# Signed depthwise 3x3 convolution after a group norm: three instead of four pieces of a right side wait in their own buffer, ten instead of nine groups of bands are held, and flags have five buffers instead of four

## The chip, the cores and the metric

The kernel runs on one core of a Trainium2 chip. The metric is the device time of one execution in microseconds (us). The kernel before takes 1262.59 us, the median of 3 runs (1261.47 to 1268.63).

## What is computed

The input x has 16 images of 112 x 112 positions and 256 channels in float32. The output is x plus a depthwise 3x3 convolution of the signs of the group-normed x with the signs of the taps. A group is 8 neighbouring channels, and there are 32 of them.

```python
def _gn(v, G=32, eps=1e-5):
    g = v.reshape(B_, H_, W_, G, C_ // G)
    m = jnp.mean(g, axis=(1, 2, 4), keepdims=True)
    s = jnp.var(g, axis=(1, 2, 4), keepdims=True)
    return ((g - m) / jnp.sqrt(s + eps)).reshape(v.shape)
xq = ste_sign(x); kq = ste_sign(kernel)           # +1 where >= 0, else -1
out = conv_general_dilated(xq, rhs, (1, 1), 'SAME', feature_group_count=C)
x = x + _L0_conv_ref(_gn(x), L0_conv_kernel)
```

The sign of a normed value only asks whether the value is at or above its group's mean, so the kernel needs the sums of the groups, a comparison, and the convolution.

## The kernel before

**Staging.** Rows of an image lie on the partitions. An image is cut into a left and a right side of 56 columns; a side is 14 pieces of 4 columns and all channels. A load of a piece brings 512 KB, a store of one writes 448 KB. Three slots hold one side each, and sides go round them: the right side of image i+1 lands in the slot of the left side of image i, and the left side of image i+2 in that of the right side of image i. A side is worked on in its place (the result is added to x in the slot) and then stored from it.

**The waiting buffer.** The first AHEAD pieces of the next right side can't land in their slot before the left side there is done. They land in a buffer of their own, `waiting`, and ScalarE copies them into the slot later (L390). The other pieces are loaded into the slot piece by piece as its stores come home. SyncE issues all transfers, in one order written by hand:

```python
def turn_left(i):
    sp.wait_ge(added, STEPS * i + JOINT_END)
    for k in range(AHEAD, PIECES + STORE_LEAD):
        if k < PIECES:
            store(i, 0, k)
        n = k - STORE_LEAD
        if i + 1 < IMAGES and n >= AHEAD:
            sp.wait_ge(stored[0][n], 16 * (i + 1))   # and stored[0][n + 1]
            load(i + 1, 1, n)
    for k in range(AHEAD):
        store(i, 0, k)
```

`load_ahead` (the waiting pieces of the next image) stands ahead of `turn_left`; `turn_right` follows it and begins with a wait for the image's last add.

**Sums.** ScalarE sums each of the 32 groups in three parts (L366): the left side in its slot, the waiting pieces, the rest of the right side. The last part needs all right pieces. TensorE makes means of the sums in six batches (L425), the first two of one pair of groups each; VectorE's flags of a batch wait for its means.

**Steps.** A step is a pair of groups (16 channels) on one side. An image has 32: 15 on the left, 2 joint steps (one group each, both sides), 15 on the right in reverse order. In a step VectorE compares (`flag`, L559, or `joint_flag`, L546), TensorE multiplies flags with bands (`conv`, L452, 48 products, or L461 in a joint step), and VectorE adds the result to x (`add`, L584, or `joint_add`, L574 to L577). In this text flag n, products n and add n are those of step n, and "the turn" is the stretch from the last add of an image (add 31) to the first flag of the next one. Results go through 3 PSUM buffers, so that products of step n wait for add n-3. The list `BEHIND` says for each step up to which flag VectorE goes before it makes the step's add.

**Bands.** TensorE's weights are bands of the taps, 2704 bytes a partition for each group. GpSimd builds a group in one instruction (L334). HELD groups fit into the room. The last ones of a side are still there when the next side begins, in reverse order; the others, BUILDS = GROUPS - HELD a side, are built anew. A build waits until the products that use the group under it are done.

Of the kernel before, what the change touches and what calls it, by code (L numbers as in the profile page):

```python
# [26 lines left out]

STORE_LEAD = 5

AHEAD = 4  # L30
AHEAD_COLS = AHEAD * CW
PAIR = 2
PAIRS = GROUPS // PAIR
# [5 lines left out]
APART = PAIRS - JOINT  # L39
# [3 lines left out]
PARTS = 3  # L43
SUMS = PARTS * GROUPS

HELD = 9
BUILDS = GROUPS - HELD


# [4 lines left out]


LEAD = 3
BEHIND = (1, 3, 5, *range(6, APART + PAIR), *[APART + PAIR - 1],
          *[n for k in range(1, JOINT) for n in [APART + PAIR * (k + 1) - 1] * PAIR],
          JOINT_END - 1, JOINT_END,
          *[min(JOINT_END + k, STEPS - 1) for k in (2, 4, *range(5, APART + LEAD))])  # L60
FLAG_BUFS = 4
FLAG_BYTES = PC * (SW + 1)
CONV_BUFS = 3
MATS = TAPS * GC
# [12 lines left out]
def conv_preact(nc: bass.Bass, x: bass.AP, kern: bass.AP, out: bass.AP):  # L77
# [6 lines left out]
    with ExitStack() as ctx:  # L84
# [10 lines left out]
        waiting = sb("waiting", [FULL, AHEAD_COLS, C], F32)  # L95
        bands = sb("bands", [ROWS, HELD * GROUP_BYTES], FP8)
        pattern = sb("pattern", [ROWS, GROUPS, MATS, PERIOD], FP8)
# [48 lines left out]
        in_word = scratch[:, TAPS + 6, 0:H // WORD]  # L146
        band_words = bands[:, :].bitcast(U32).rearrange("p (g n) -> p g n", g=HELD)
        band_ints = bands[:, :].bitcast(I32).rearrange("p (g n) -> p g n", g=HELD)
        pattern_ints = pattern[:, :, :, :].rearrange("p g m b -> p g (m b)").bitcast(I32)
# [31 lines left out]
        def _(sp):  # L181
# [4 lines left out]
            def load(i, side, k):  # L186
                rows = LOAD_ROWS if i < IMAGES - 1 else H
                cols, at = piece(side, k)
                if side == 1 and k < AHEAD:
                    landing, landed = waiting[0:rows, k * CW:(k + 1) * CW, :], waiting_loaded  # L190
# [16 lines left out]
            def load_ahead(i):  # L207
                sp.wait_ge(moved, i)
                for k in range(AHEAD):
                    load(i, 1, k)  # L210
# [10 lines that stand above are left out]
                        sp.wait_ge(stored[0][n], 16 * (i + 1))  # L221
                        if n + 1 < PIECES:
                            sp.wait_ge(stored[0][n + 1], 16 * (i + 1))
# [3 lines that stand above are left out]
# [45 lines left out]
        def _(pool):  # L272
# [52 lines left out]
            def build(g):  # L325


                dst = band_ints[:, g % HELD, 0:MATS * H // 4].rearrange(
                    "p (m a b) -> p m a b", m=MATS, b=PW)
# [292 lines left out]
```

## Time and profile before

| what | us |
|---|---|
| median of 3 runs | 1262.59 |
| the profiled execution, device time | 1270.06 |
| its span in the profile | 1268.3 |
| VectorE busy | 1057.5 |
| GpSimd busy | 984.0 |
| TensorE products busy | 891.3 |
| ScalarE busy | 744.2 |

The profiled execution is 7.5 us above the median of the runs, and lies 1.8 us longer than its span. Busy times of engines overlap with one another and with the transfers. A wait of an engine is put down to what ended it.

### The profile page before, as it was taken

To read this page: it belongs to the slowest core of one execution; us is meant where nothing else is said; L and a number is where in the kernel's file an instruction comes from. 1 tells how busy PE (TensorE), PEld (TensorE's weight loads), DVE (VectorE), ACT (ScalarE), POOL (GpSimd) and SP (SyncE) were. 2 spreads that over 40 slices of the span, in tenths; PEclk is the share of its full clock that TensorE was granted. 3 is DMA by queue.
4 is the path that set the end of the run, shared out by engine and by line. 5 is a ranking of instruction groups with operands and counts; after the bars stand their busy time and mean duration, and the time that the engine had idled before them with its cause. 6 is when DMAs were issued, how large, how long until landed. Compare 5 with 4: busy or idle time off the path is not lost.

```text
span 1268.3 us, 55641 instructions
## 1 busy us (share of the span) xinstructions
PE 891.3 (70%) x24208; PEld 861.3 (68%) x24208; DVE 1057.5 (83%) x1042; ACT 744.2 (59%) x3109; POOL 984.0 (78%) x780
## 2 busy tenths in 40 slices
PE   1377868677677777768676776767767687677773
PEld 0367768677676777768676776767667686676762
DVE  3398988989799887889989898997878978789794
ACT  5992385592838559084673828567382865718600
POOL 8297986878698786888968788886768868689594
PEclk9998978879889888887979898897878968888797
DMA  9839999999999998999999999999999999899949
GB/s 375 325 120 371 378 393 332 391 358 409 378 368 374 359 396 320 390 376 339 395 358 403 358 399 380 347 391 354 379 335 371 371 353 363 330 322 324 311 144 266
DMA packets 134903, 444.03 MB, mean 350 GB/s; under 512 B 14819, under 2 KB 29155, under 8 KB 134662
## 3 DMA queue, kind: packets, MB, share of 16 engines
q1 hardware_dynamic: 134662, 440.47, 94.0%
q8 instruction: 193, 3.16, 0.9%
q14 instruction: 48, 0.39, 0.1%
HBM read 234.89 MB, written 205.52 MB: 347 GB/s over the span
## 4 chain that ended last, share of the span: by engine, by line
PE 43%; POOL 19%; issue 16%; DMA 9%; DVE 7%; SPq 3%; ACT 3%; POOLq 0%; DVEq 0%; ACTq 0%
PE conv L452 38%; POOL bands L334 19%; DMA out_dram<-slots 5%; DVE flags L559 4%; DMA slots<-x_dram 4%; PE conv L461 2%; PE averages L425 2%; ACT slots L366 2%; SPq L203 2%; SPq L194 1%; DVE slots L584 1%; ACT waiting L366 1%; DVE slots L574 1%; DVE slots L577 0%; DVE slots L576 0%
## 5 line engine op out<-in xcount | busy, mean ns | idle before, releaser
L334 POOL TENSOR_TENSOR bands<-pattern,word_mask 124x672 int32<-124x672 int32 x745 | 966.4, 1337 | 238.6 <-PE conv L452 160.0
L452 PE MATMUL conv<-flags,bands 124*128 124x56 fp8e4 (+1 forms) x23040 | 797.6, 199 | 294.9 <-issue 217.9
L452 PEld LDWEIGHTS conv<-flags,bands 124*128 124x128 fp8e4 x23040 | 773.8, 104 | 318.8 <-issue 317.1
L366 ACT ACTIVATE slots<-slots 112x320 f32<-112x320 f32 (+1 forms) x1024 | 518.9, 509 | 442.2 <-DMA slots<-x_dram 442.2
L584 DVE TENSOR_TENSOR slots<-slots,conv 112x896 f32<-112x896 f32 x480 | 519.6, 1084 | 135.5 <-PE conv L452 133.2
L559 DVE TENSOR_TENSOR flags<-slots,averages 112x912 fp8e4<-112x912 f32 x480 | 521.2, 1099 | 40.6 <-PE averages L425 40.4
L366 ACT ACTIVATION_READ_ACCUMULATOR slots<-slots 112x1 f32 x1024 | 192.2, 188 | 0.0
L366 ACT ACTIVATE waiting<-waiting 112x128 f32<-112x128 f32 x512 | 149.8, 294 | 0.5
L425 PE MATMUL averages<-sums,averager 112*112 112x2 f32 (+4 forms) x384 | 65.2, 278 | 45.3 <-POOL sums L339 33.1
L366 ACT ACTIVATION_READ_ACCUMULATOR waiting<-waiting 112x1 f32 x512 | 95.8, 187 | 0.0
L425 PEld LDWEIGHTS averages<-sums,averager 112*112 112x112 f32 x384 | 59.3, 227 | 47.1 <-issue 35.1
L390 ACT COPY slots<-waiting 112x4096 f32<-112x4096 f32 x16 | 57.6, 3597 | 0.0
L461 PE MATMUL conv<-joint_flags,bands 124*128 124x111 fp8e4 (+1 forms) x768 | 46.7, 222 | 9.3 <-issue 9.2
L461 PEld LDWEIGHTS conv<-joint_flags,bands 124*128 124x128 fp8e4 x768 | 43.3, 102 | 10.6 <-issue 10.4
L546 DVE TENSOR_TENSOR joint_flags<-slots,averages 112x896 fp8e4<-112x896 f32 x32 | 34.7, 1083 | 0.0
L574 DVE TENSOR_TENSOR slots<-slots,conv 112x896 f32<-112x896 f32 x22 | 23.9, 1085 | 9.0 <-PE conv L461 8.2
L339 POOL TENSOR_TENSOR sums<-sums 112x32 f32<-112x32 f32 x16 | 4.0, 251 | 25.5 <-ACT waiting L366 25.4
L408 PE MATMUL conv<-slots 124*124 124x512 fp8e4 (+1 forms) x16 | 6.2, 540 | 10.6 <-POOL slots L290 9.5
L394 ACT CAST pattern<-conv 124x768 fp8e4<-124x768 f32 x4 | 7.4, 1907 | 9.3 <-PE conv L408 9.3
L408 PEld LDWEIGHTS conv<-slots 124*124 124x124 fp8e4 x16 | 2.6, 210 | 13.6 <-POOL slots L290 9.5
L526 DVE CAST pattern<-conv 124x768 fp8e4<-124x768 f32 x4 | 7.4, 1918 | 4.5 <-PE conv L408 4.5
L576 DVE TENSOR_TENSOR slots<-slots,conv 112x448 f32<-112x448 f32 x10 | 6.2, 618 | 3.2 <-PE conv L461 3.0
(24 smaller groups left out, 32.3 us busy)
## 6 DMA issues: line engine op xcount, KB each, us to landing
out_dram<-slots SPq DMA_DIRECT2D x434, 448.0 KB, 7.6
slots<-x_dram SPq DMA_DIRECT2D x360, 512.0 KB, 7.4
waiting<-x_dram SPq DMA_DIRECT2D x60, 512.0 KB, 8.7
slots<-x_dram SPq DMA_DIRECT2D x24, 448.0 KB, 8.0
out_dram<-slots SPq DMA_DIRECT2D x28, 224.0 KB, 4.0
slots<-x_dram SPq DMA_DIRECT2D x16, 112.0 KB, 5.6
waiting<-x_dram SPq DMA_DIRECT2D x4, 448.0 KB, 13.3
slots<-kern_dram SPq DMA_DIRECT2D x1, 9.0 KB
```

The costliest lines, as they stand in the source:

```text
L194: sp.dma_start(landing, x_rows[i * H:i * H + rows, at, :]).then_inc(landed, 16)
L203: sp.dma_start(out_rows[i * H:(i + 1) * H, at, channels], slots[0:H, slot_of(i, side), cols, channels]).then_inc(stored[side][k], 16)
L334: nc.gpsimd.tensor_tensor(dst, src, msk, ALU.mult).then_inc(bands_ready, 1)
L366: nc.scalar.activation(here, here, ACT.Copy, accum_out=sums[:, part, g:g + 1]).then_inc(sums_ready, 1)
L390: nc.scalar.copy(right[:, 1:1 + AHEAD_COLS, :], waiting[0:H, :, :]).then_inc(moved, 1)
L425: average = nc.tensor.matmul(averages[b % 2][:, these], averager[:, :].to_broadcast([H, H]), sums[:, part, these], start=part == 0, stop=p ...
L452: product = nc.tensor.matmul(sums_to[:, lo:hi], bands[:, at:at + FULL], moving[:, lo + off:hi + off], start=dw == 1, stop=dw == 2)
L461: product = nc.tensor.matmul(sums_to[:, lo:hi], bands[:, at:at + FULL], moving[:, lo + off:hi + off], start=dw == 1, stop=dw == 2)
L546: nc.vector.tensor_tensor(here, src, means_of(q, SW), ALU.is_ge, saturate=False).then_inc(flags_ready, 1)
L559: nc.vector.tensor_tensor(step_flags(s)[0:H].rearrange("p q w c -> p w q c"), src, means_of(q, SW + 1), ALU.is_ge, saturate=False).then_in ...
L574: nc.vector.tensor_tensor(here, here, result, ALU.add).then_inc(added, 1)
L584: nc.vector.tensor_tensor(here, here, result[:, 0:SW, :], ALU.add).then_inc(added, 1)
```

## The change

Three constants and one list change, all at the head of the file; the functions that read them are the same.

```diff
-AHEAD = 4
+AHEAD = 3
-HELD = 9
+HELD = 10
-BEHIND = (1, 3, 5, *range(6, APART + PAIR), *[APART + PAIR - 1],
+BEHIND = (1, 3, 5, 7, *range(8, APART + PAIR), *[APART + PAIR - 1] * 2,
-FLAG_BUFS = 4
+FLAG_BUFS = 5
```

A piece in the waiting buffer takes 4096 bytes a partition. A group of bands takes 2704 and a flag buffer 912, which is 3616 together. APART is 15, PAIR is 2, and JOINT_END is 17.

VectorE's order on the left side, from flag 4 on. The rows name the line and what it writes and reads; `flags` rows are flags, `conv` rows are adds, and the digit behind `averages` is the buffer of means. Before:

```order
L559 TENSOR_TENSOR flags<-slots,averages1 112x57x4x4 x2
L584 TENSOR_TENSOR slots<-slots,conv2 112x56x16
L559 TENSOR_TENSOR flags<-slots,averages1 112x57x4x4
L584 TENSOR_TENSOR slots<-slots,conv0 112x56x16
L559 TENSOR_TENSOR flags<-slots,averages0 112x57x4x4
L584 TENSOR_TENSOR slots<-slots,conv1 112x56x16
L559 TENSOR_TENSOR flags<-slots,averages0 112x57x4x4
L584 TENSOR_TENSOR slots<-slots,conv2 112x56x16
```

And now:

```order
L559 TENSOR_TENSOR flags<-slots,averages1 112x57x4x4 x2
L584 TENSOR_TENSOR slots<-slots,conv2 112x56x16
L559 TENSOR_TENSOR flags<-slots,averages1 112x57x4x4
L559 TENSOR_TENSOR flags<-slots,averages0 112x57x4x4
L584 TENSOR_TENSOR slots<-slots,conv0 112x56x16
L559 TENSOR_TENSOR flags<-slots,averages0 112x57x4x4
L584 TENSOR_TENSOR slots<-slots,conv1 112x56x16
L559 TENSOR_TENSOR flags<-slots,averages0 112x57x4x4
L584 TENSOR_TENSOR slots<-slots,conv2 112x56x16
```

Flag 7, the first that reads the fifth batch of means, now stands ahead of add 3 instead of behind it, and each flag after it on the left is one place earlier too.

VectorE's order at the end of the left side, from flag 14 to the first flag of the right side (flags of the joint steps are the rows of L546, their adds those of L574). Before:

```order
L559 TENSOR_TENSOR flags<-slots,averages1 112x57x4x4
L584 TENSOR_TENSOR slots<-slots,conv2 112x56x16
L546 TENSOR_TENSOR joint_flags<-slots,averages1 112x56x4x4
L584 TENSOR_TENSOR slots<-slots,conv0 112x56x16
L546 TENSOR_TENSOR joint_flags<-slots,averages1 112x56x4x4
L584 TENSOR_TENSOR slots<-slots,conv1 112x56x16
L584 TENSOR_TENSOR slots<-slots,conv2 112x56x16
L574 TENSOR_TENSOR slots<-slots,conv0 112x2x56x8
L559 TENSOR_TENSOR flags<-slots,averages1 112x57x4x4
```

And now:

```order
L559 TENSOR_TENSOR flags<-slots,averages1 112x57x4x4
L584 TENSOR_TENSOR slots<-slots,conv1 112x56x16
L546 TENSOR_TENSOR joint_flags<-slots,averages1 112x56x4x4
L584 TENSOR_TENSOR slots<-slots,conv2 112x56x16
L546 TENSOR_TENSOR joint_flags<-slots,averages1 112x56x4x4
L584 TENSOR_TENSOR slots<-slots,conv0 112x56x16
L584 TENSOR_TENSOR slots<-slots,conv1 112x56x16
L584 TENSOR_TENSOR slots<-slots,conv2 112x56x16
L574 TENSOR_TENSOR slots<-slots,conv0 112x2x56x8
L559 TENSOR_TENSOR flags<-slots,averages1 112x57x4x4
```

The adds that follow one another without a flag between them, 13 to 15 before, are now 12 to 15.

SyncE's order around the end of a left side (loads into slots and into `waiting`, stores from slots). Before:

```order
L194 DMA waiting<-x_dram 128x1024 x4
L203 DMA out_dram<-slots 112x1024 x6
L194 DMA slots<-x_dram 128x1024
L203 DMA out_dram<-slots 112x1024
L194 DMA slots<-x_dram 128x1024
L203 DMA out_dram<-slots 112x1024
L194 DMA slots<-x_dram 128x1024
L203 DMA out_dram<-slots 112x1024
L194 DMA slots<-x_dram 128x1024
L203 DMA out_dram<-slots 112x1024
L194 DMA slots<-x_dram 128x1024 x6
L203 DMA out_dram<-slots 112x1024 x10
```

And now:

```order
L194 DMA waiting<-x_dram 128x1024 x3
L203 DMA out_dram<-slots 112x1024 x6
L194 DMA slots<-x_dram 128x1024
L203 DMA out_dram<-slots 112x1024
L194 DMA slots<-x_dram 128x1024
L203 DMA out_dram<-slots 112x1024
L194 DMA slots<-x_dram 128x1024
L203 DMA out_dram<-slots 112x1024
L194 DMA slots<-x_dram 128x1024
L203 DMA out_dram<-slots 112x1024
L194 DMA slots<-x_dram 128x1024
L203 DMA out_dram<-slots 112x1024
L194 DMA slots<-x_dram 128x1024 x6
L203 DMA out_dram<-slots 112x1024 x9
```

One load has gone from ahead of the first six stores to behind them, and one store from the end (the last row, where the left side's last stores and the right side's first six stand together) to ahead of the last loads.

## Rows read from the trace of the kernel before

**Rows 1.** The page: span, and busy us of each engine (share, instructions).
```profile
span 1268.3 us, 55641 instructions
PE 891.3 (70%) x24208; PEld 861.3 (68%) x24208; DVE 1057.5 (83%) x1042; ACT 744.2 (59%) x3109; POOL 984.0 (78%) x780
```
**Rows 2.** The page, transfers: rate in 40 slices, totals, the share of 16 engines.
```profile
GB/s 375 325 120 371 378 393 332 391 358 409 378 368 374 359 396 320 390 376 339 395 358 403 358 399 380 347 391 354 379 335 371 371 353 363 330 322 324 311 144 266
DMA packets 134903, 444.03 MB, mean 350 GB/s; under 512 B 14819, under 2 KB 29155, under 8 KB 134662
...
q1 hardware_dynamic: 134662, 440.47, 94.0%
```
**Rows 3.** Stretches of images 7 and 8, last five columns: clock, DMA share, rate.
```profile
core 0: us, PE busy (x) PEld busy (x) DVE busy (x) ACT busy (x) POOL busy (x), PEclk, DMA share, GB/s
608.00:643.00 35.00, 23.82 (x724) 23.13 (x724) 30.22 (x31) 27.89 (x129) 29.92 (x24) 0.90 1.02 396
643.00:656.00 13.00, 11.04 (x208) 10.90 (x209) 10.34 (x11) 12.92 (x57) 7.00 (x6) 0.61 0.97 333
656.00:683.00 27.00, 18.66 (x566) 18.19 (x566) 24.90 (x25) 5.17 (x9) 22.86 (x18) 0.94 1.00 386
```
**Rows 4.** The waits: total us, times, longest.
```profile
ACT slots L366 <- DMA slots<-x_dram: 442.2, 30, 31.8
...
PE conv L452 <- issue: 217.9, 125, 4.7
...
DVE slots L584 <- PE conv L452: 133.2, 122, 3.7
...
DVE flags L559 <- PE averages L425: 40.4, 6, 33.3
...
PE conv L452 <- POOL bands L334: 26.2, 30, 3.0
...
PE averages L425 <- ACT slots L366: 10.0, 10, 3.2
```
**Rows 5.** The turn into image 8: ScalarE, then VectorE, then TensorE, in time.
```profile
643.08 0.47 ACT L366 ACTIVATE slots<-slots 112x320 f32<-112x320 f32 x1 [3.06 <-DMA slots<-x_dram]
...
642.33 1.09 DVE L584 TENSOR_TENSOR slots<-slots,conv 112x896 f32<-112x896 f32 x1 [0.38 <-PE conv L452]
644.60 2.20 DVE L559 TENSOR_TENSOR flags<-slots,averages 112x912 fp8e4<-112x912 f32 x2 [1.17 <-PE averages L425]
...
644.14 0.36 PE L425 MATMUL averages<-sums,averager 112*112 112x2 f32 x2 [1.48 <-ACT slots L366]
```
**Rows 6.** The turns into images 1 and 6: first right sum, first flag.
```profile
118.66 0.47 ACT L366 ACTIVATE slots<-slots 112x320 f32<-112x320 f32 x1 [23.31 <-DMA slots<-x_dram]
...
121.02 2.12 DVE L559 TENSOR_TENSOR flags<-slots,averages 112x912 fp8e4<-112x912 f32 x2
...
489.46 0.47 ACT L366 ACTIVATE slots<-slots 112x320 f32<-112x320 f32 x1 [2.75 <-DMA slots<-x_dram]
...
495.41 2.11 DVE L559 TENSOR_TENSOR flags<-slots,averages 112x912 fp8e4<-112x912 f32 x2
```
**Rows 7.** SyncE's issues around the end of the left side of image 7.
```profile
598.48 6.20 SPq L194 DMA_DIRECT2D slots<-x_dram  x6
604.73 2.61 SPq L194 DMA_DIRECT2D waiting<-x_dram  x4
609.04 2.70 SPq L203 DMA_DIRECT2D out_dram<-slots  x6
619.64 0.36 SPq L194 DMA_DIRECT2D slots<-x_dram  x1
...
628.78 7.14 SPq L194 DMA_DIRECT2D slots<-x_dram  x6
```
**Rows 8.** Transfers: KB each and median us from issue to landing.
```profile
out_dram<-slots SPq DMA_DIRECT2D x434, 448.0 KB, 7.6
...
waiting<-x_dram SPq DMA_DIRECT2D x60, 512.0 KB, 8.7
```
**Rows 9.** ScalarE's groups by shape: busy us, mean ns of one.
```profile
L366 ACT ACTIVATE slots<-slots 112x320 f32<-112x320 f32 x512 | 232.0, 455 | 76.2 <-DMA slots<-x_dram 76.2
...
L366 ACT ACTIVATE waiting<-waiting 112x128 f32<-112x128 f32 x512 | 149.8, 294 | 0.5
```
**Rows 10.** Image 8: GpSimd's builds, and the products before the joint steps.
```profile
654.26 24.60 POOL L334 TENSOR_TENSOR bands<-pattern,word_mask 124x672 int32<-124x672 int32 x19 [0.33 <-PE conv L452]
...
676.74 2.84 PE L452 MATMUL conv<-flags,bands 124*128 124x56 fp8e4 x96 [2.99 <-POOL bands L334]
```
**Rows 11.** Image 8, VectorE: two flag and add pairs in line, an add that waited.
```profile
664.40 1.08 DVE L584 TENSOR_TENSOR slots<-slots,conv 112x896 f32<-112x896 f32 x1
665.40 1.10 DVE L559 TENSOR_TENSOR flags<-slots,averages 112x912 fp8e4<-112x912 f32 x1
666.41 1.09 DVE L584 TENSOR_TENSOR slots<-slots,conv 112x896 f32<-112x896 f32 x1
...
678.28 1.09 DVE L584 TENSOR_TENSOR slots<-slots,conv 112x896 f32<-112x896 f32 x1 [1.05 <-PE conv L452]
```

## The prediction, made before the changed kernel ran

> **What bounds the kernel now.** I read the page first. VectorE is busy 83% of the span and GpSimd 78% [rows 1], and the 16 transfer engines are busy 94% of it [rows 2]: three candidates, and a share alone does not choose. Next the slices: the rate of the transfers swings between 320 and 409 GB/s in the middle of the run [rows 2]. Cutting images 7 and 8 at their turns gives the reason. The transfer engines are busy all the time, but they move 386 to 396 GB/s in the body of an image and 333 in the 13 us about the turn [rows 3], where TensorE also shows its lower clock in part (0.61). So neither the bytes nor one engine holds everything; the turns matter.
>
> The waits say what ends last there. ScalarE waits 442.2 us for loads, which costs nothing by itself. But VectorE waits for means six times, 40.4 us in all [rows 4]; the longest, 33.3, is the start of the program, so five of the 15 turns lose 7.1 us together. The same five turns show in TensorE's list: its mean products wait for ScalarE's sums ten times, two a turn, 10.0 us. One such turn is shown [rows 5]: right pieces are there and the first right sum begins at 643.08, means begin at 644.14, the first flag at 644.60, 1.5 us behind the first sum, although the last add had begun at 642.33. An unhindered turn has 1.0 us from add 31 to the next flag.
>
> The other ten turns have slack: the time from the first right sum to the first flag, less those 1.5 us. Two are shown [rows 6]: 118.66 to 121.02, slack 0.9, and 489.46 to 495.41, slack 4.5. Read alike, the ten are 0.9, 3.2, 0.8, 4.5, 1.7, 1.2, 1.2, 3.0, 1.9 and 3.3 (turns into images 1, 2, 3, 6, 7, 10 to 14).
>
> Within an image VectorE's rhythm is a flag and an add in 2.01 us (664.40 to 666.41) [rows 11]. It falls behind when TensorE is late: 133.2 us over 122 waits. TensorE for its part is held 217.9 us in 125 pauses in which nothing that the profile shows is waited for, and 26.2 us in 30 waits for bands [rows 4]. Bands are the smaller cause.
>
> **The change, part by part.**
>
> *Three waiting pieces: the right side lands later.* The issues around the end of a left side decide a turn [rows 7]. The waiting loads are issued until about 607.3, and a waiting load lands a median 8.7 us after its issue [rows 8], so the transfers still have work when the left side ends and its first six stores go out at 609.04. The first slot load follows at 619.64. From there a pair of a store and a load goes every (628.78 - 619.64) / 4 = 2.3 us; then come the last six loads, 7.1 us of issue, and the right side is complete at 643.08 [rows 5]. The change adds one pair to this row of pairs: +2.3 us. It also takes one load of 512 KB from the queue ahead of it; at 396 GB/s [rows 3] that is 1.3 us, which come back if the queue has no gap at 609, and nothing comes back if it has run dry. So the right side lands between 1.0 and 2.3 us later measured from the left side's end. I take 1.5, nearer the full queue, as the waiting loads are fresh when the stores go out. Where the left side ends 3 or 4 us later, the queue has run further down.
>
> The five turns that wait already lose it in full: 5 x 1.5 = 7.5 us. Of the others, those with a slack below 1.5 lose the difference: 0.6 + 0.7 + 0.3 + 0.3 = 1.9. Together **+9.4 us**. With 1.0 it is 5.0 + 0.3 = 5.3; with 2.3 it is 11.5 + 6.1 = 17.6 (1.4, 1.5, 0.6, 1.1, 1.1, 0.4 for the six slacks below 2.3). Shifts add up over the turns, because what follows in an image is measured from its turn.
>
> *Three waiting pieces: ScalarE.* A sum over 320 elements takes 455 ns, one over 128 takes 294 [rows 9]: 0.84 ns an element. The waiting sums (96 elements) take 32 x 32 x 0.84 = 0.86 us less, the last part that much more; the copy of L390 is a quarter shorter. The first image's last part starts behind the waiting sums, not behind a load, so its first flag comes **-0.9 us** earlier. At the later turns ScalarE idles for loads ahead of the last part (3.06 us) [rows 5], and its first two sums there are 0.03 us longer each: nothing.
>
> *Ten groups of bands.* Builds fall from 745 to 10 + 16 x 44 = 714, 31 less of 1.29 us (24.60 / 19) [rows 10]: 40 us of GpSimd's busy time, and one build sooner, 1.3 us, for each band that is needed in a side. Of the end this buys only what TensorE waits for bands and VectorE then waits for TensorE. Bounds: nothing, and 26.2 us [rows 4]. VectorE's share is smaller: bands are 26.2 of the 26.2 + 217.9 us that hold TensorE, a ninth, and a ninth of VectorE's 133.2 us is 14. Part of that is a pause moved from one place to the next (2.99 us of it precede an add that is late by 1.05) [rows 10, 11], and what is won ahead of a turn that waits for its right side is lost there. I take **-4 us**, range 0 to -12. GpSimd's start-up has one build more (1.3 us) and a quarter more to fill in the flags; both lie under VectorE's wait of 33.3 us ahead of the first flag [rows 4].
>
> *Flags one step earlier, a fifth buffer.* The number of VectorE's instructions is the same and add 13 stands at its old place. But adds 3 to 12 each stand one flag, 1.0 us, later, and products of step n wait for add n-3. TensorE may thus start steps 6 to 15 up to 1.0 us later, while adds 12 to 15, now in one run, come at 1.0 us each and ask for results faster than TensorE's 1.4 us a step (96 products, two steps, in 2.84) [rows 10]. Flags themselves are not what TensorE waits for in the body of a side: flag n+3 was made before add n, and add n is asked for anyway. So the lead buys nothing that I can see, and takes a microsecond of TensorE's head start; the pauses [rows 4] then reach VectorE a little more often. Bounds: 0, and 1.0 us in each of 16 images. With ten bands the band of step 14 comes 1.3 us sooner, about when add 11 now ends, so the two edits fit each other. I take **+2 us**.
>
> Flag 7 now needs the fifth batch of means before add 3. TensorE makes it behind the products of step 3, for which add 3 waits too, so the wait is the batch itself, two products of 0.36 us [rows 5] and as many again at most, once an image; I count it within the 2 us.
>
> **Sum.** +9.4 - 0.9 - 4 + 2 = +6.5 us on the profiled execution's 1270.06, so 1276.6 for a like execution. That execution lies 7.5 us above the median; the terms are differences, so I set them on the median: 1262.6 + 6.5 = **1269 us**. A measurement of this kernel tells about 0.5%, 6.3 us, from no change; the forecast lies on that edge, a little on the slower side.
>
> **The rivals.**
>
> *Bytes rule, nothing moves.* The same 440.47 MB go through engines that are 94% busy [rows 2], and the stretches show no idle transfer time [rows 3]. If the rate is set by memory, moving one load behind six stores changes nothing: the pair that is added was going to be paid for in any order, and the turn finds its right side as before. Against it: 396 GB/s in the body and 333 at the turn say that order and latency matter. It gives 1262.6 - 0.9 and a few tenths for bands, 1256 to 1266. The Trainium skill (DMA: Bandwidth & Descriptors, "Where 436 GB/s comes from") says that for transfers between HBM and SBUF the memory side binds, at about 358 GB/s a core. By that figure 440.47 MB need 1230 us, an estimate from the page, and the kernel would be at its bound. The trace does not agree for this one running core: 396 GB/s were held for 35 us [rows 3].
>
> *Bands win.* GpSimd is freed of 40 us, TensorE's 26.2 us of waits for bands go, and the right side was early enough: faster. The place is the end of each side, where the bands come last (676.74) [rows 10]; the price is up to 12 us won. It decides when the right side lands less than 0.5 us later, for then the 5 waiting turns lose 2.5 us at most: 1262.6 + 2.5 - 0.9 - 10 = 1254. For it: GpSimd was last in 30 waits. Against it: 125 pauses of TensorE that bands don't touch.
>
> *The queue runs dry.* If the transfers have no work left when the stores of the left side go out, the whole pair is lost: 17.6 - 0.9 - 2 + 3 = +18, 1280. For it: one waiting load less makes this more likely, above all in images with a late left side. Against it: the busy share of 1.00 and more [rows 3].
>
> **How the numbers follow.** The forecast's mechanism (a later right side, partly paid back) gets 0.42, with its own range of 1263 to 1275; bytes rule 0.20; bands win 0.20; the queue runs dry 0.18. The first two and the last give the upper side, the third the lower. Range 1255 to 1281: below it lie the best cases of the bands, above it a dry queue with the full 1.0 us an image for the flags. Slower by over 0.5% (above 1268.9): about 0.24 of the first case and the last, 0.42. Within: 0.18 of the first, 0.17 of the second, 0.05 of the third, 0.40. Faster (below 1256.3): 0.18.
>
> **What would show each step.** Right sides later: more than five turns in which VectorE waits for means, and over 12 us of it behind the first (now 7.1); a time from the first stores of a left side to the first right sum of 35 us and more where it is 34.0 now (609.04 to 643.08). Bands: TensorE's waits for them below 15 us, GpSimd idle some 40 us more. Flags: VectorE's waits for products at adds 12 to 15 of an image up, or not. Start-up: first flag 0.9 us earlier. The prediction is wrong if the waits for means do not grow (the bytes or the slack hide the shift), or if VectorE's 133.2 us of waits for products fall by more than 8.

## The result: slower, and by more than forecast

| | before | changed |
|---|---|---|
| median of the runs, us | 1262.99 (4 runs, 1261.47 to 1268.63) | 1284.72 (4 runs, 1272.68 to 1286.77) |
| ratio to before | | 1.0144, 95% interval 1.0074 to 1.0214 |
| the profiled execution, us | 1270.06 | 1285.47 |
| its span | 1268.3 | 1283.6 |

The forecast was 1269 in a range of 1255 to 1281, a loss of 6.5 us. On another chip, 12 runs of the changed kernel gave 1.0086 (1.0042 to 1.0131). Both say slower; between them the loss is 11 to 18 us. All ratios are taken from the fast runs alone, those within 1.5% of the fastest of their kernel; over all its runs the medians of this second comparison give 1.0060. Runs also scattered more than I had assumed from three of them: on one of the later chips the kernel before went from 1253 to 1288 us.

The page of the changed kernel, the lines that answer to [rows 1, 2]: span, busy us, and the transfers.

```profile
span 1283.6 us, 55579 instructions
PE 889.5 (69%) x24208; PEld 855.2 (67%) x24208; DVE 1055.3 (82%) x1042; ACT 730.6 (57%) x3109; POOL 944.0 (74%) x749
DMA packets 134903, 444.03 MB, mean 346 GB/s; under 512 B 14819, under 2 KB 29155, under 8 KB 134662
q1 hardware_dynamic: 134662, 440.47, 93.5%
```

GpSimd did 40 us less, as worked out, and the bytes are the same. The waits answer to [rows 4]:

```profile
ACT slots L366 <- DMA slots<-x_dram: 470.3, 30, 27.5
PE conv L452 <- issue: 183.0, 115, 4.2
DVE slots L584 <- PE conv L452: 111.4, 102, 3.8
DVE flags L559 <- PE averages L425: 74.4, 15, 32.3
PE averages L425 <- ACT slots L366: 49.6, 28, 6.3
PE conv L452 <- DVE slots L584: 43.2, 76, 1.5
PE conv L452 <- POOL bands L334: 7.8, 11, 1.8
```

VectorE now waits for means 15 times, once at the start and at 14 of the 15 turns, 42.1 us behind the first wait instead of 7.1. It waits 22 us less for products, TensorE's pauses are 35 us less, and its waits for bands have fallen from 26.2 to 7.8. So bands and products got better, and the turns ate that and more.

A turn and the end of a left side in the changed kernel, image 8 (ScalarE's first right sum, VectorE's last add and first flag, SyncE's issues); they answer to [rows 5, 7, 9]:

```profile
732.84 0.49 ACT L366 ACTIVATE slots<-slots 112x352 f32<-112x352 f32 x1 [7.45 <-DMA slots<-x_dram]
```

```profile
731.83 1.09 DVE L584 TENSOR_TENSOR slots<-slots,conv 112x896 f32<-112x896 f32 x1 [1.15 <-PE conv L452]
734.59 2.12 DVE L559 TENSOR_TENSOR flags<-slots,averages 112x912 fp8e4<-112x912 f32 x2 [1.68 <-PE averages L425]
```

```profile
690.43 1.38 SPq L194 DMA_DIRECT2D waiting<-x_dram  x3
698.56 7.51 SPq L203 DMA_DIRECT2D out_dram<-slots  x6
706.20 1.51 SPq L194 DMA_DIRECT2D slots<-x_dram  x1
...
717.77 8.06 SPq L194 DMA_DIRECT2D slots<-x_dram  x6
```

```profile
L366 ACT ACTIVATE slots<-slots 112x352 f32<-112x352 f32 x512 | 245.7, 482 | 145.0 <-DMA slots<-x_dram 145.0
...
L366 ACT ACTIVATE waiting<-waiting 112x96 f32<-112x96 f32 x512 | 136.1, 268 | 0.5
```

The first right sum comes 1.0 us behind the last add here, and the first flag 1.75 behind that. The waiting loads are out at 691.8, and 6.8 us pass before the first store. At the same place in the kernel before they are out at 680.1, and 5.0 us pass:

```profile
678.26 1.87 SPq L194 DMA_DIRECT2D waiting<-x_dram  x4
685.16 5.66 SPq L203 DMA_DIRECT2D out_dram<-slots  x6
```

In the mean of images 1 to 14 this stretch is 5.1 and 5.0 us in two profiles of the kernel before, and 8.0 and 7.5 in two of the changed one. Pairs go every (717.77 - 706.20) / 5 = 2.3 us, as before.

Where the transfers are idle is seen by cutting two stretches of 6 us from image 5: when its left side ends, and its turn. The last two columns are the transfers' busy share and rate. Image 5 is one of the clearer cases. Before:

```profile
457.00:463.00 6.00, 3.83 (x127) 3.75 (x128) 6.00 (x7) 4.30 (x15) 5.85 (x6) 1.00 1.03 410
492.00:498.00 6.00, 4.50 (x103) 4.45 (x101) 4.20 (x4) 6.00 (x28) 0.00 (x0) 0.78 0.34 109
```

Changed:

```profile
473.00:479.00 6.00, 4.86 (x165) 4.72 (x165) 6.00 (x7) 6.00 (x23) 6.00 (x6) 1.00 0.75 246
506.00:512.00 6.00, 2.03 (x26) 1.89 (x27) 2.12 (x2) 3.96 (x17) 0.00 (x0) 0.61 1.02 414
```

Before, the transfers ran at 410 GB/s through the end of the left side and were done ahead of the turn, which did not wait for them. Now they stand partly idle at the left side's end and run at 414 GB/s through a turn in which VectorE is busy 2.12 of 6 us.

Single images differ much, so here are the means over images 1 to 14 of the transfers' busy share, in a stretch from 4 us before to 2 us after the start of add 16, the last of the left and joint steps, and in one from 1 us before to 5 us after the start of add 31. (The share adds up the times of packets and can pass 1 a little.) The three kernels in the middle move only transfers and are explained below.

| kernel | end of the left side | turn |
|---|---|---|
| before, two profiles | 1.01, 1.02 | 0.79, 0.80 |
| place_only (one load moved) | 0.97 | 0.84 |
| store_only (one store moved) | 0.94 | 0.87 |
| place_and_store (both moved) | 0.76 | 1.00 |
| changed, two profiles | 0.76, 0.82 | 0.96, 0.95 |
| two_waiting (two waiting pieces) | 0.28 | 1.01 |

So the idle time has moved from the turn, where it cost nothing, to the end of the left side, from where the turn then misses it.

### The profile page after: what moved, and what is told of

Its sections match the earlier page's. It is cut to its first block, busy times and chain, and to the rows that moved or that the text cites. A ratio compares the mean times of both kernels' runs of the same rounds, so it can differ in the third digit from the quotient of the medians.

```text
span 1283.6 us, 55579 instructions
## 1 busy us (share of the span) xinstructions
PE 889.5 (69%) x24208; PEld 855.2 (67%) x24208; DVE 1055.3 (82%) x1042; ACT 730.6 (57%) x3109; POOL 944.0 (74%) x749
## 4 chain that ended last, share of the span: by engine, by line
PE 28%; DMA 18%; DVE 18%; SPq 17%; issue 13%; ACT 3%; POOL 2%; DVEq 0%; ACTq 0%
PE conv L452 24%; SPq L203 12%; DVE flags L559 10%; DMA slots<-x_dram 9%; DMA out_dram<-slots 9%; DVE slots L584 6%; SPq L194 5%; ACT slots L366 3%; PE conv L461 2%; POOL bands L334 2%; PE averages L425 2%; DVE slots L574 1%; ACT waiting L366 1%; DVE slots L577 0%; DVE joint_flags L546 0%
## 5 line engine op out<-in xcount | busy, mean ns | idle before, releaser
L334 POOL TENSOR_TENSOR bands<-pattern,word_mask 124x672 int32<-124x672 int32 x714 | 925.9, 1336 | 298.0 <-PE conv L452 191.7
L452 PE MATMUL conv<-flags,bands 124*128 124x56 fp8e4 (+1 forms) x23040 | 788.9, 198 | 271.5 <-issue 183.0
L452 PEld LDWEIGHTS conv<-flags,bands 124*128 124x128 fp8e4 x23040 | 761.7, 103 | 298.8 <-issue 297.8
L366 ACT ACTIVATE slots<-slots 112x352 f32<-112x352 f32 (+1 forms) x1024 | 532.6, 522 | 470.3 <-DMA slots<-x_dram 470.3
L584 DVE TENSOR_TENSOR slots<-slots,conv 112x896 f32<-112x896 f32 x480 | 517.2, 1079 | 112.4 <-PE conv L452 111.4
L366 ACT ACTIVATE waiting<-waiting 112x96 f32<-112x96 f32 x512 | 136.1, 268 | 0.5
L425 PE MATMUL averages<-sums,averager 112*112 112x2 f32 (+4 forms) x384 | 68.6, 281 | 81.8 <-ACT slots L366 49.6
L461 PE MATMUL conv<-joint_flags,bands 124*128 124x111 fp8e4 (+1 forms) x768 | 49.6, 230 | 12.8 <-issue 11.8
L461 PEld LDWEIGHTS conv<-joint_flags,bands 124*128 124x128 fp8e4 x768 | 46.4, 107 | 13.9 <-issue 13.9
L390 ACT COPY slots<-waiting 112x3072 f32<-112x3072 f32 x16 | 43.8, 2739 | 0.0
L546 DVE TENSOR_TENSOR joint_flags<-slots,averages 112x896 fp8e4<-112x896 f32 x32 | 34.5, 1078 | 0.0
L574 DVE TENSOR_TENSOR slots<-slots,conv 112x896 f32<-112x896 f32 x22 | 23.8, 1083 | 12.6 <-PE conv L461 12.2
```

The source lines that it names most:

```text
L334: nc.gpsimd.tensor_tensor(dst, src, msk, ALU.mult).then_inc(bands_ready, 1)
L366: nc.scalar.activation(here, here, ACT.Copy, accum_out=sums[:, part, g:g + 1]).then_inc(sums_ready, 1)
L390: nc.scalar.copy(right[:, 1:1 + AHEAD_COLS, :], waiting[0:H, :, :]).then_inc(moved, 1)
L425: average = nc.tensor.matmul(averages[b % 2][:, these], averager[:, :].to_broadcast([H, H]), sums[:, part, these], start=part == 0, stop=p ...
L452: product = nc.tensor.matmul(sums_to[:, lo:hi], bands[:, at:at + FULL], moving[:, lo + off:hi + off], start=dw == 1, stop=dw == 2)
L461: product = nc.tensor.matmul(sums_to[:, lo:hi], bands[:, at:at + FULL], moving[:, lo + off:hi + off], start=dw == 1, stop=dw == 2)
```

## The experiments

For reading them, I took from each trace the starts of four instructions in every image: first flag, add 16 (the last of the left and joint steps), add 31, and the first right sum of the next image. Means over images 1 to 14, us:

| kernel | first flag to add 16 | add 16 to add 31 | turn | add 16 to first right sum | that to first flag | whole image |
|---|---|---|---|---|---|---|
| before, two profiles | 39.5, 39.5 | 34.8, 34.4 | 1.6, 1.6 | 33.3, 33.0 | 3.0, 3.0 | 75.8, 75.5 |
| changed, two profiles | 40.2, 39.9 | 33.0, 33.1 | 3.6, 3.0 | 34.8, 34.4 | 1.9, 1.8 | 76.9, 76.0 |
| three_only, two | 39.9, 40.6 | 32.7, 32.8 | 3.6, 3.4 | 34.6, 34.5 | 1.7, 1.8 | 76.2, 76.8 |
| three_and_ten, two | 39.7, 39.6 | 33.0, 33.8 | 3.5, 2.7 | 34.7, 34.7 | 1.8, 1.8 | 76.2, 76.1 |
| three_and_lead | 40.3 | 33.2 | 3.6 | 35.1 | 1.7 | 77.1 |
| two_waiting | 40.1 | 32.4 | 6.8 | 37.4 | 1.8 | 79.2 |
| place_only | 39.6 | 34.7 | 1.8 | 34.0 | 2.6 | 76.1 |
| store_only | 39.9 | 33.7 | 2.6 | 34.2 | 2.1 | 76.2 |
| place_and_store | 40.6 | 32.9 | 3.5 | 34.8 | 1.6 | 77.1 |
| before_lead7 | 40.3 | 35.0 | 1.2 | 33.7 | 2.5 | 76.5 |

The columns add up in two ways: left, right and turn; or left, landing and what follows it. Each profile is of one execution, and two executions of one kernel differ by up to 0.8 us in a column (the right half of three_and_ten), so a few tenths of a microsecond tell little. The run lead_only is not in the table: the execution profiled, 1277.08 us, lies 6 us above the median of its runs.

**One part of the change at a time.** First three waiting pieces alone.

```diff
-AHEAD = 4
+AHEAD = 3
```

> Three waiting pieces alone; nine groups of bands, four flag buffers and the old order of flags stay. Theory A, the later right side is most of the loss: ScalarE's first right sum comes 1.5 us later after the left side's last add (33.3 before, 34.8 after), nearly every turn waits for means, and the kernel is 8 to 14 us slower than before. Theory B, the earlier flags are most of the loss: no more than 5 us slower than before. Rival to both, the three edits only hurt together: within 3 us of before.

Measured: ratio 1.0108 (1.0066 to 1.0150), about 14 us slower, with all 15 turns waiting for means. Theory A stands.

Then three pieces with ten groups of bands: the changed kernel without its fifth flag buffer and its new list.

```diff
-AHEAD = 4
+AHEAD = 3
-HELD = 9
+HELD = 10
```

> Three waiting pieces and ten groups of bands; the old order of flags and four flag buffers. Only the fifth flag buffer and the earlier flags are undone from the changed kernel. Theory B: adds 13 to 15 wait less, joint steps end 0.7 to 1.0 us earlier after an image's first flag, and as the right side's landing is measured from there, every turn comes that much earlier: 8 to 12 us faster than the changed kernel. Theory A: the flags cost next to nothing, within 4 us of the changed kernel. On the bands both say the same: a right half 1 to 2 us shorter than with nine groups, given back at the turn, so within 4 us of the run with three waiting pieces alone.

Measured: 1.0066 (1.0031 to 1.0101), 5 us better than three pieces alone. Against the changed kernel's first ratio (1.0144) that looked like a price of 10 us for the earlier flags, as theory B had it; but the two were timed on different chips.

The earlier flags alone:

```diff
-BEHIND = (1, 3, 5, *range(6, APART + PAIR), *[APART + PAIR - 1],
+BEHIND = (1, 3, 5, 7, *range(8, APART + PAIR), *[APART + PAIR - 1] * 2,
-FLAG_BUFS = 4
+FLAG_BUFS = 5
-dynamic_dma_scratch_size=1024
+dynamic_dma_scratch_size=256
```

> Earlier flags and five flag buffers alone, with four waiting pieces and nine groups of bands; the room of 144 bytes that is short comes from the scratch for dynamic transfers of GpSimd (1024 to 256 bytes), which the kernel does not use. Theory B: adds 13 to 15 wait 0.7 us an image longer, 7 to 14 us slower than before. Theory A: 0 to 4 us slower.

Measured: 0.9997 (0.9956 to 1.0039). With four waiting pieces the earlier flags cost nothing that can be told, at most 5 us by the interval, which speaks against theory B.

Then the step once more in the same direction:

```diff
-AHEAD = 3
+AHEAD = 2
```

> The changed kernel with two waiting pieces instead of three. Theory A: the landing of the right side moves by another pair of a store and a load, 1.5 to 2.4 us a turn, and now no turn has any slack to eat up: 22 to 36 us slower than the changed kernel (about 1307 to 1320). Rival, the landing is set by bytes and not by the place of the loads: within 5 us of the changed kernel.

Measured: 1.0445 (1.0407 to 1.0482), by the ratios 38 to 45 us above the changed kernel, so the direction is theory A's and the cost lies above its 22 to 36. The first right sum comes 2.6 to 3.0 us later still and the turn is 6.8 us. This is the run that shows the idle time best. The row is 6 us of image 8 as its left side ends, with a transfer share of 0.11:

```profile
705.00:711.00 6.00, 4.92 (x119) 4.78 (x116) 4.62 (x6) 5.84 (x21) 2.19 (x2) 0.89 0.11 41
711.00:745.00 34.00, 22.65 (x687) 21.41 (x683) 29.02 (x29) 20.34 (x109) 26.53 (x22) 0.93 0.98 363
```

**The same four at three pieces, side by side on one chip.** The parts had been compared over two chips, so I ran them again together: the changed kernel, it without the earlier flags, it without the tenth group (HELD = 9), and three pieces alone.

> The changed kernel again, on the same chip as the three below, so that the flags and the tenth group of bands can be read at three waiting pieces in one comparison. 1.2 to 1.8% slower than before, as in its first runs.

Measured: 1.0086 (1.0042 to 1.0131), below what was expected.

> Three waiting pieces alone, again. 0.8 to 1.3% slower than before. Theory B (flags cost only once the right side is what every turn waits for): 5 to 10 us faster than three pieces with the earlier flags and nine groups of bands.

Measured: 1.0147 (1.0079 to 1.0214), a little above what was expected.

> Three waiting pieces and ten groups of bands with the old order of flags, again. 0.4 to 1.0% slower than before. Theory B: 7 to 12 us faster than the changed kernel. If the earlier flags cost nothing: within 3 us of it.

Measured: 1.0075 (1.0027 to 1.0122), 0.1% from the changed kernel.

> The changed kernel with nine groups of bands instead of ten: three waiting pieces and the earlier flags. Theory B: the earlier flags lengthen the left side by 0.7 us an image, 1.5 to 2.2% slower than before. With ten bands less than nothing is left of that if the two edits fit each other, so this run would be slower than the changed kernel by 5 us or more; if the tenth group only shortens the right side, which then waits at the turn, within 4 us of it.

Measured: 1.0156 (1.0091 to 1.0221), 0.1% from three pieces alone. The ratio itself lies in theory B's range; that theory falls because three pieces without the earlier flags are as slow.

The earlier flags move nothing that can be told (+0.1% with nine groups and with ten). The tenth group is worth 0.7% in either row, some 9 us, where the first pair of runs had said 0.4%. TensorE's waits for bands show it. The first row is three pieces alone (second run), the next one of three pieces with ten groups (second run):

```profile
PE conv L452 <- POOL bands L334: 26.6, 33, 2.7
```

```profile
PE conv L452 <- POOL bands L334: 15.0, 18, 3.6
```

**The worth of bands and of the buffer at the other end.** Seven groups with four pieces (HELD = 7), and seven with five pieces (AHEAD = 5, HELD = 7):

> The kernel before with seven groups of bands held instead of nine; four waiting pieces. Each band comes 2.6 us later in its side. Theory A, bands are a small cause beside TensorE's pauses: 8 to 16 us slower than before. Theory C, GpSimd is nearly the bound and each group held is worth its 1.3 us in both sides of all images: 60 us slower or more.

Measured: 1.0173 (1.0118 to 1.0228), about 22 us, 11 for each group; 6 us above theory A's upper end, far from C. TensorE waited 105.9 us for bands.

> Five waiting pieces and seven groups of bands: the buffer changed the other way. To be read against the run with four waiting and seven held. Theory A, the transfers have idle time between the last waiting load and the first store of a left side, and a waiting piece more fills it: with four pieces that gap is small and few turns wait, so 0 to 7 us faster than four and seven. Rival, each waiting piece is worth what the step from four to three cost, at any number: 12 to 20 us faster than four and seven.

Measured: 1.0268 (1.0211 to 1.0325), 12 us slower than four and seven, against both theories. The first right sum came 2.0 us earlier (30.6 against 32.6) and no turn could use it, since these turns did not wait: 1.1 us in the mean. What it cost is in the body of the image, which grew by 1.5 us. TensorE's pauses grew too, from 132.4 to 168.9:

```profile
PE conv L452 <- issue: 132.4, 103, 3.2
```

```profile
PE conv L452 <- issue: 168.9, 120, 4.2
```

**A second profile of before**, to see whether its slack was typical.

> The kernel before once more, for a second profile. Theory A's count of five waiting turns came from one execution of 1270 us. If the slack in it was typical, three to seven turns wait for means here as well and the time from the left side's last add to the first right sum is 33 to 33.5 us in the mean. Rival, the first profile was an odd one: nine or more turns wait.

Measured: 1264.22 us in its one execution; seven waits for means, the start's among them, and 8.7 us behind that one; 33.0 us from add 16 to the first right sum. The slack read from the first profile was typical.

**The distance of loads behind stores** (STORE_LEAD), in the changed kernel and in the one before. First 3 instead of 5, changed kernel:

> The changed kernel with loads issued three stores behind instead of five. Theory A, the landing of the right side is set by the work that the transfers have behind the left side's last add, eleven stores and eleven loads, and the sum is the same: within 6 us of the changed kernel. Rival, it is set by the time from a store's issue to the issue of the load behind it: first right sum 2 us or more earlier after the left side's end, 20 us faster or more.

Measured: 1.0364 (1.0308 to 1.0420), 28 to 35 us slower than the changed kernel, which neither theory had. The first right sum comes 2.1 us or more later (36.9), in a profile of the fastest execution, 17 us below the median. Ahead of its loads SyncE waited for stores 200 times there, 289 us in all, against 62 times and 92 us in the changed kernel: a load waits for its store, and three stores in flight are too few here.

> The kernel before with loads seven stores behind instead of five. With three behind the changed kernel was 2.2 to 2.8% slower than with five and the first right sum 2.1 us later, so the wait of a load for its store matters. If more stores in flight go on helping, the first right sum comes up to 1 us earlier and the kernel is up to 6 us faster than before; if stores alone in front move less a microsecond than a mix of both, it comes later, 5 us slower or more.

Measured: 1.0037 (1.0003 to 1.0071), the first right sum at 33.7, 0.4 to 0.8 later.

> The changed kernel with loads seven stores behind instead of five, the same question where every turn waits for the right side: faster than the changed kernel by up to 12 us if the waits of loads for stores hold the landing, slower by 5 us or more if the first stores alone run slow.

Measured: 1.0136 (1.0089 to 1.0183), the first right sum at 35.4, 0.7 to 1.1 later than in the changed kernel, and a ratio between nothing and 0.5% above that kernel's two. Of the three distances tried none did better than five; more in front does not help the landing.

**A buffer in between.** 14 columns wait (pieces of 4, 4, 4 and 2 columns; the last two pieces of a side have 5) and ten groups are held.

```diff
-AHEAD_COLS = AHEAD * CW
+EDGES = (0, 4, 8, 12, *range(14, 47, 4), 51, 56)
+AHEAD_COLS = EDGES[AHEAD]
-HELD = 9
+HELD = 10
-dynamic_dma_scratch_size=1024
+dynamic_dma_scratch_size=512
```

> Between the two kernels: the waiting buffer has 14 columns (three pieces of 4 and one of 2; the last two pieces of a side have 5) and ten groups of bands are held, with the old order of flags. Half of what the third step down cost (about 8 us) and the full worth of the tenth group (6 to 9 us): within 5 us of before. If a turn is so sensitive that the first half of a piece costs nothing, since it only takes up slack: up to 8 us faster than before.

Measured: 1.0046 (1.0011 to 1.0082). The loss of 6 us is less than the changed kernel's and just over the 5 that were expected; it does not beat the one before. No version here does.

**What in three pieces costs: the load's place, the store's, or something else.** These three keep four waiting pieces, nine groups and the old flags, and move only transfers. One: the fourth waiting load goes behind the first six stores.

```diff
 def load_ahead(i):
-    for k in range(AHEAD):
+    for k in range(AHEAD - 1):
 def turn_left(i):
         if k < PIECES:
             store(i, 0, k)
+        if k == AHEAD + STORE_LEAD and i + 1 < IMAGES:
+            load(i + 1, 1, AHEAD - 1)
```

> The kernel before with one thing moved: the fourth waiting load is issued behind the left side's first six stores instead of ahead of them. Four pieces, nine bands, the old order of flags, the same ten pairs of stores and loads behind them. Theory D, what the missing waiting load costs is its own time, moved from a stretch in which the transfers would else run dry to one in which every turn waits for them: first right sum 1.0 to 1.4 us later after the left side's end, 5 to 12 us slower than before, over half of what three pieces cost. Rival, the eleventh pair is the cost, through the wait of a load for its store, and the place of the load is free: within 3 us of before.

Measured: 1.0018 (0.9983 to 1.0053). The first right sum comes 0.7 to 1.0 us later and the slack takes nearly all of it. Theory D's size is not met: the load alone costs 2 us, with an interval of -2 to 7.

Two: the fourth piece's store goes to the head of the left side's stores.

```diff
-    for k in range(AHEAD, PIECES + STORE_LEAD):
+    for k in range(AHEAD - 1, PIECES + STORE_LEAD):
...
-    for k in range(AHEAD):
+    for k in range(AHEAD - 1):
         store(i, 0, k)
```

> The kernel before with one store moved: the left side's fourth piece is stored at the head of its stores instead of behind the last loads, so eleven stores stand among the ten loads; the fourth waiting load stays where it was. Theory E, a turn's slack soaks up the first microsecond by which the right side lands later, and each half of the change alone (one load, one store) stays within it: first right sum 0.7 to 1.3 us later after the left side's end, 0 to 5 us slower than before. Rival, the store is the half that costs, as loads wait for stores: 8 to 14 us slower.

Measured: 1.0018 (0.9983 to 1.0053), the first right sum 0.9 to 1.2 us later. The same 2 us: nearly all within the slack.

Three: both at once, with the load waiting for the stores of pieces 3 and 4 as three pieces would have it.

> Both moves at once: the transfers stand in exactly the order that three waiting pieces give, but the fourth piece still lands in the waiting buffer and ScalarE's work, the bands, the flags and the buffers are those of before. If the order of the transfers is the whole cause of what three waiting pieces cost: first right sum 1.3 to 1.8 us later, 12 to 18 us slower than before, fourteen turns waiting. Rival, half of that cost or more comes from elsewhere (ScalarE's shapes, the slot that is filled later): no more than 7 us slower.

Measured: 1.0125 (1.0069 to 1.0180), 16 us with an interval of 9 to 23, and all 15 turns waiting. The waits of this kernel (its lines stand four further down), first VectorE for means, then TensorE's pauses:

```profile
DVE flags L563 <- PE averages L429: 69.0, 16, 33.7
```

```profile
PE conv L456 <- issue: 178.2, 123, 5.5
```

So the order of the transfers is the cause of what three waiting pieces cost, all of it as far as these runs can tell (16 us against 14 and 19): ScalarE's shapes, the copy and the bands are those of before here. And the cost is not a sum. Each half costs about 2 us, both cost 16; the intervals allow 14 for the halves together at the most and 9 for both at the least, so that the excess is likely, but its size is loose.

## Why the prediction was right in sign and wrong in size

**Right: the landing, but not for its whole reason.** The forecast put it 1.0 to 2.3 us later and took 1.5. The traces have 1.1 to 1.8, 1.4 between the means of the pairs, and the two single moves (about 0.8 and 1.0 us) add up to what both did together (1.7). From the first store of a left side to the first right sum it is 1.4 us more as well (32.2 and 31.8 before, 33.6 and 33.2 changed); the mark of 35 us had been set by one turn of 34.0, and the turn of the changed kernel shown above has 34.3. The 1.5 was chosen as "nearer the full queue". The transfers do stand partly idle there now (shares of 0.76 and 0.82), and by the prediction's own rule nothing comes back from a queue that has run dry. That the number fits is in part luck.

**Wrong: what the landing costs, +9.4 us.** This is the step that failed, as the prediction put it: "The five turns that wait already lose it in full ... Of the others, those with a slack below 1.5 lose the difference." Three pieces alone measured 1.0108 and 1.0147, 14 and 19 us. The count of waiting turns is itself off by a little, without harm to the sum: of the five waits behind the start's, one of 0.21 us belongs to the second flag of image 10, and the turn into image 9 has no slack but waits only 0.08 us. What matters is that the count assumed that the rest of an image stays as it is. It does not. Of the later landing the slack took 1.2 us in the mean: the time from the first right sum to the first flag fell from 3.0 to 1.8. That leaves 0.3 us an image, 4 us in all, less than forecast, where the turns are. At the same time the right half became mostly 1.3 to 2.1 us shorter, as TensorE pauses less in it, and the turn took all of that back: 36.0 to 36.3 us from add 16 to the next first flag before (right half and turn), and 36.1 to 36.8 with three pieces. The larger part of the loss in these profiles is in the left half, 39.5 us before and 39.9 to 40.6 with three pieces and nine groups, 0.4 to 1.1 us an image or 6 to 17 us in all. The prediction had no term there. It had itself named a sign of being wrong, a fall of VectorE's waits for products by more than 8 us: they fell from 133.2 to 111.4.

**Where the left half's time goes is only partly shown.** Where two products of the same step start more than 0.45 us apart, TensorE has paused. The sums of these distances from image 1 on, us:

| kernel | left half and joint steps | right half |
|---|---|---|
| before, two profiles | 105, 109 | 136, 129 |
| changed, two | 114, 113 | 93, 102 |
| three_only, two | 110, 110 | 90, 85 |
| place_only | 112 | 121 |
| store_only | 111 | 114 |
| place_and_store | 115 | 86 |
| two_waiting | 117 | 83 |

The pauses leave the right half, at whose head the transfers now stand partly idle, and 1 to 10 us of them (12 with two pieces) come to the left half, which now begins with the transfers at full rate. But place_only has 3 to 7 us more of them there too, and its left half is 39.6 us. All of TensorE's time in the left half, means over images 1 to 14, does not single out the pauses either:

| kernel | left half | TensorE idle | TensorE busy | granted clock |
|---|---|---|---|---|
| before, two profiles | 39.5, 39.5 | 9.0, 9.5 | 30.5, 30.1 | 0.83, 0.85 |
| three_only, two | 39.9, 40.6 | 9.3, 9.2 | 30.6, 31.4 | 0.83, 0.81 |
| three_and_lead | 40.3 | 9.5 | 30.9 | 0.83 |
| place_and_store | 40.6 | 9.4 | 31.2 | 0.81 |

Where the left half is longest, TensorE is not idle for longer; its instructions are busy for longer, at a lower granted clock. Whether the later turn brings that clock about is not shown. The profiled executions of three_only_2 and place_and_store had 0.861 and 0.862 over their whole span, and the means over all runs of the two kernels are 0.867 and 0.867, those of the kernel before beside them 0.868 and 0.870: part of the 1.1 us may be no more than the execution that was profiled. So the cost of the new order of transfers is measured as a whole, and why the left half carries part of it stays open; no run here changed the left half's transfers alone.

**The tenth group, -4 us.** Right in sign and within its bounds: 5 and 9 us in two comparisons. The taken value was low, for a wrong reason: "what is won ahead of a turn that waits for its right side is lost there" holds for the right half alone. A left half that ends earlier starts the left side's stores earlier, and so moves the landing with it: it took 39.7 and 39.6 us in three_and_ten, 39.9 and 40.6 in three_only.

**The earlier flags, +2 us.** Nothing measurable: 0.9997 alone, +0.1% twice at three pieces. That adds 12 to 15 would ask too fast is in the traces: VectorE's waits at these adds are 43 to 45 us in the three profiles at three pieces with the earlier flags, and 31 to 34 in five of the six without, the two of the kernel before among them (42 in the sixth). The times say that other waits shrink by as much.

**Start-up, -0.9 us.** The first flag came 0.5 to 1.0 us earlier (50.4 and 50.7 in the changed kernel's profiles, 51.4 and 51.2 before).

**The rivals.** Bands did not win: they gave 5 to 9 of the 10 us which that rival had counted on, but the landing was 1.4 us later and not under 0.5. That the bytes hide the shift is out: the same bytes in another order cost 16 us. "The queue runs dry" came nearest in its picture, a busy share of 0.75 at the end of the left side and 0.11 with two pieces, and nearest in its size (1280). It was given 0.18 and the landing it assumed, 2.3 us later, was not what happened; the share of 1.00 held against it had been read from stretches of 13 to 35 us, too long to show a gap of 2 us.

## What to carry to other kernels

When transfers are busy nearly all the time, ask where their few idle microseconds are, before and after: moved from a place that nobody waits for to one ahead of a deadline, they are lost. Two small delays that each fit in the slack are not priced by pricing each alone; take the sum first and the slack from it. And a change in the order of transfers can change more than the landing: compare every part of the loop before and after, TensorE's pauses and its granted clock with it, not only the wait that you look at.

## What the runs showed of the hardware

TensorE's pauses come at even distances. In the timeline of before, runs of products between two pauses have 125 or 126, wherever no wait lies between:

```profile
663.58 5.00 PE L452 MATMUL conv<-flags,bands 124*128 124x55 fp8e4 x125 [2.01 <-issue]
670.07 3.68 PE L452 MATMUL conv<-flags,bands 124*128 124x56 fp8e4 x126 [1.49 <-issue]
```

The profile's page lists a queue of instruction transfers beside the data:

```profile
q8 instruction: 193, 3.16, 0.9%
```

That is 16.4 KB each, and TensorE's 49,416 instructions in the trace (the products, their weight loads and 1,000 of its sequencer), divided by 256, are 193.0. The Trainium skill (Runtime: NRT & Kernel Launch, "Instruction fetch mechanics") says that an engine's instructions are refilled in blocks of 16 KiB, 256 instructions, and that crossing a block is mostly hidden. A product with its weight load is two instructions, so 128 products a block fit what the rows show. The trace ties the pauses to these transfers. Of the kernel before's 117 pauses over 0.4 us that are put to "issue", 116 begin at the same place of a block, 193 or 194 instructions on when TensorE's instructions are counted off by 256, and 116 end 1.2 to 1.7 us behind the end of a packet of this queue, where a moment picked at random would do so in 8 of 100 cases. In place_and_store 111 and 109 of 112 do so. "Mostly hidden" does not hold for this kernel: 217.9 us of pauses in 125 places before, up to 4.7 us each. Their sum changes with the order of transfers: in place_and_store nothing else is changed, and they fell from 217.9 (216.4 in the second profile) to 178.2. That a refill waits behind data in the transfer engines is the likely reason for their length, but argued only. A packet of q8 itself takes 1.0 us in busy stretches as in others, so such a wait would lie ahead of it, and with longer turns some refills may also just fall into a wait for something else.
